# A selective scan on VectorE: each pair's product with C is issued one scan later

## The edit

The wait and the product of pair p, which stood behind the pair's second scan, become a function that is called between the two scans of pair p + 1. The product of pair 7 stays behind the last scan of its tile. Waits, operands and signals of every instruction are the same.

```diff
+                    def times_c(p):
+
+                        dve.wait_ge(s_sum, m * 8 + (ORDER_Y.index((p + 4) % 8) + 1 + (8 if p >= 4 else 0)))
+                        dve.wait_ge(s_scan, m * NS + (2 * p + 2 + 8))
+                        h2 = ps[:, HB + 2 * (p % 2):HB + 2 * (p % 2) + 2, :]
+                        tt_(g[:, p % 4, :, :], h2, rep[:, NS + 2 * p:NS + 2 * p + 2, :], ALU.mult).then_inc(s_g, 1)
+
                     for p in range(8):
                         scan(2 * p)
+                        if p:
+                            times_c(p - 1)
                         scan(2 * p + 1)
 
                         if p == 1 and early >= 1:
...
                         if K == LAST:
                             late_norm(j, p)
-
-                        dve.wait_ge(s_sum, m * 8 + (ORDER_Y.index((p + 4) % 8) + 1 + (8 if p >= 4 else 0)))
-                        dve.wait_ge(s_scan, m * NS + (2 * p + 2 + 8))
-                        h2 = ps[:, HB + 2 * (p % 2):HB + 2 * (p % 2) + 2, :]
-                        tt_(g[:, p % 4, :, :], h2, rep[:, NS + 2 * p:NS + 2 * p + 2, :], ALU.mult).then_inc(s_g, 1)
+                    times_c(7)
```

## What the kernel has to compute

```python
delta = jax.nn.softplus(dt @ Wdt.T + dt_bias)
def step(state, xs):
    d_t, B_t, C_t, u_t = xs
    dA = jnp.exp(d_t[..., None] * A)
    state = dA * state + (d_t * u_t)[..., None] * B_t[:, None, :]
    y_t = jnp.einsum('bdn,bn->bd', state, C_t)
    return (state, y_t)
_, ys = jax.lax.scan(step, init, xs)
y = jnp.swapaxes(ys, 0, 1) + u * D_param
y = y * jax.nn.silu(gate)
```

## Where the time went without the edit

| what | before |
|---|---|
| time, median of 3 runs | 3587.28 us (3586.81 to 3590.97) |
| the profiled execution's own time | 3582.38 us |
| its span | 3580.5 us |
| TensorE (PE) busy | 3125.9 us, 87% |
| VectorE (DVE) busy | 2565.3 us, 72% |
| ScalarE (ACT) busy | 1567.4 us, 44% |
| GpSimd (POOL) busy | 1807.8 us, 50% |
| mean granted TensorE clock | 0.943 of full speed |

### Profiler output for the unedited kernel

How to read it: one execution, slowest core, us unless ns; L and a number is a source line. 1 busy time by engine, 2 the same in 40 slices (tenths; PEclk the granted TensorE clock), 3 DMA queues, 4 the chain that set the end, 5 groups by cost and what they waited for, 6 DMA issues and landing times.

```text
span 3580.5 us, 30101 instructions
## 1 busy us (share of the span) xinstructions
PE 3125.9 (87%) x8668; PEld 1610.5 (45%) x8668; DVE 2565.3 (72%) x2715; ACT 1567.4 (44%) x2778; POOL 1807.8 (50%) x758
## 2 busy tenths in 40 slices
PE   3699999698899999889999998899999778677787
PEld 1344444585344445663444466544444323223375
DVE  2545643343999994559999935699998588888734
ACT  2232330343566663335666532366665333434221
POOL 6134110000888882028888810388887377777500
PEclk9899999898999999989999998899999889899898
DMA  8334300232011113331111133111111134234252
GB/s 219 62 69 92 72 21 24 96 100 70 25 45 45 45 50 112 125 123 40 45 44 43 45 136 112 58 45 45 45 46 57 42 101 150 89 103 130 85 179 77
DMA packets 98464, 278.72 MB, mean 78 GB/s; under 512 B 11142, under 2 KB 27072, under 8 KB 98240
## 3 DMA queue, kind: packets, MB, share of 16 engines
q1 hardware_dynamic: 89152, 243.99, 20.4%
q0 software_dynamic: 9216, 33.56, 4.8%
HBM read 239.76 MB, written 37.75 MB: 78 GB/s over the span
## 4 chain that ended last, share of the span: by engine, by line
PE 34%; DVE 26%; ACT 8%; issue 8%; DMA 3%; POOL 1%; ACTq 1%; DVEq 1%; POOLq 0%; SPq 0%
DVE l_ps L1810 17%; PE l_ps L1199 12%; PE l_ps L1362 11%; DVE l_g L1828 7%; PE l_ps L1335 4%; PE l_ps L1288 3%; PE l_ps L1212 3%; DMA l_ring<-in_w_out 2%; ACT l_ps L1582 2%; ACT L1483 1%; POOL l_dBu L1172 1%; ACT l_s L1437 1%; ACT l_spl L1439 1%; ACT l_taps L1449 1%; PE l_ps L1193 1%
## 5 line engine op out<-in xcount | busy, mean ns | idle before, releaser
L1172 POOL TENSOR_TENSOR l_dBu<-l_s,l_rep 128x2048 f32<-128x2048 f32 x256 | 1162.0, 4540 | 55.7 <-DVE l_ps L1810 55.4
L1335 PE MATMUL l_ps<-l_g,l_ident 128*128 128x512 f32 x1536 | 798.7, 646 | 177.9 <-DVE l_g L1828 176.2
L1582 ACT ACTIVATE l_ps<-l_s,l_cols 128x512 f32<-128x512 f32 x1024 | 678.2, 683 | 423.5 <-DVE l_g L1828 390.9
L1212 PE MATMUL l_ps<-l_xT,l_ring 128*128 128x512 f32 x1536 | 701.2, 595 | 3.4 <-ACT l_u L1483 3.4
L1828 DVE TENSOR_TENSOR l_g<-l_ps,l_rep 128x1024 f32<-128x1024 f32 x512 | 626.0, 1223 | 27.4
L1810 DVE TENSOR_TENSOR_SCAN l_ps<-l_ps,l_state,l_dBu 128x512 f32<-128x512 f32 x512 | 631.0, 1276 | 6.8 <-ACT l_ps L1582 6.2
L1810 DVE TENSOR_TENSOR_SCAN l_ps<-l_ps,l_dBu 128x512 f32<-128x512 f32 x512 | 598.7, 1215 | 0.2
L1335 PEld LDWEIGHTS l_ps<-l_g,l_ident 128*128 128x128 f32 x1536 | 304.7, 205 | 617.8 <-issue 382.7
L1212 PEld LDWEIGHTS l_ps<-l_xT,l_ring 128*128 128x128 f32 x1536 | 287.9, 190 | 384.4 <-issue 382.2
L1164 POOL TENSOR_TENSOR l_s<-l_s,l_u 128x512 f32<-128x512 f32 x64 | 81.6, 1275 | 728.1 <-DVE l_rep L1782 728.1
L1157 POOL TENSOR_TENSOR l_g<-l_g 128x512 f32<-128x512 f32 x256 | 325.0, 1270 | 51.0 <-DVE l_g L1828 40.8
(11 more groups left out here) (219 smaller groups left out, 3891.1 us busy)
## 6 DMA issues: line engine op xcount, KB each, us to landing
l_ring<-in_w_in SPq DMA_DIRECT2D x128, 512.0 KB, 3.5
l_ring<-in_w_out SPq DMA_DIRECT2D x64, 512.0 KB, 3.5
l_w_out_rows<-in_w_out SPq DMA_DIRECT2D x48, 512.0 KB, 3.7
gated_y<-l_u SPq DMA_DIRECT2D x64, 256.0 KB, 2.0
l_ring<-ffn_weights SPq DMA_DIRECT2D x32, 512.0 KB, 3.4
l_yr<-gated_y SPq DMA_DIRECT2D x48, 256.0 KB, 2.6
l_g<-in_scales SPq DMA_DIRECT2D x24, 512.0 KB, 4.3
residual<-l_H SPq DMA_DIRECT2D x16, 512.0 KB, 2.6
```

Source lines behind the costliest of these rows:

```text
L1172: nc.gpsimd.tensor_tensor(dBu[:, q % 2, :, :], du[:, par, :].unsqueeze(1).to_broadcast([P, 4, BANK]), rep[:, 4 * q:4 * q + 4, :], ALU.mult ...
L1212: ins = nc.tensor.matmul(ps[:, bank, :], ring[:, slot, P * k:P * k + P], xT[:, k, :], start=(k == 0), stop=(k == KT - 1))
L1335: ins = nc.tensor.matmul(ps[:, YB, :], ident[:], g[:, p % 4, n, :], start=(at_ == 0 and n == 0), stop=(at_ == 7))
L1582: nc.scalar.activation(ps[:, HB + n % 4, :], delta[:, par, :], ACT.Exp, scale=column(j, A_0 + n))\
```

## Timing with the edit

Change in run time: +1.3%.

| what | before | after |
|---|---|---|
| time, median | 3587.9 us (3586.81 to 3590.97) | 3633.03 us (3632.33 to 3635.43) |
| span of the profiled execution | 3580.5 us | 3630.5 us |
| TensorE (PE) busy | 3125.9 us | 3140.1 us |
| VectorE (DVE) busy | 2565.3 us | 2541.7 us |
| ScalarE (ACT) busy | 1567.4 us | 1572.7 us |

The ratio is 1.0126, with an interval of 1.0108 to 1.0143: the kernel became 45 us slower, where 23 us were forecast. Over the whole span clock and traffic did not change (mean granted TensorE clock 0.943 and 0.942, 278.72 MB both times).

What follows compares the result with a forecast made beforehand. The prediction took VectorE as all but full in the scan stages, with ScalarE's exponential of pair 2 limiting the moved scan. Its terms 25 - 8 + 6 gave +23 us, so 3610 us, range 3585 to 3630.

Steps and rivals of the forecast that it cites:

- The drain would be saved: Stage 1, between a pair's second scan and its product: 0.11 us idle per pair goes, about 0.5 us a tile.
- Stage 1 would gain 8 us: Stage 1: five pairs of a tile lose their drain, about 0.5 us a tile, 8 us in 16 tiles.
- In stages 0 and 2 the scan would wait 0.9 us for an exponential that the change does not move: Pair 2's scan, ready earlier, waits 0.9 us for ScalarE: +0.9 us in each of some 28 tiles, +25 us.
- Stage 3 would lose 6 us, 1.1 a tile less 0.5 of saved drain and partly absorbed: Stage 3, tiles where finish_y waits for TensorE: pair 1's product leaves the shadow of ScalarE's late exponential, +6 us.
- The way to the other side: Exponentials keep up in stages 0 and 2, 64 tiles each keep 0.5 us: 32 us gained, 3555 us; chance of faster 0.18.

## Afterwards

### Why the prediction was wrong

**Main cause.** VectorE's first scan of pair 2 (a tile is 16 scans in 8 pairs, 0 to 7, each pair with one product) now waits in nearly every tile for an exponential of ScalarE: its waits of that kind rose from 6.2 to 71.4 us over the kernel, and a steady tile of stages 0 and 2 from 29.08 to 30.70 us. That scan needs an exponential that stands at the end of a queue on ScalarE: two exponentials, whose banks the product of pair 7 of the tile before sets free, a table load and two SiLUs, of which the first reads TensorE's conv, a second table load and a softplus, which reads TensorE's dt product. So two loops from tile to tile meet at that scan, and the change made both longer than VectorE's own work of 29.08 us a tile.

The short loop goes through ScalarE's queue alone. From the product of pair 7 to the scan it was 8.67 us before (1224.97 to 1233.64), which VectorE filled with its own instructions, the product of pair 1 among them; ScalarE would have been ready after 8.46, some 0.21 us earlier (8.46 is what the stretch takes where the scan does wait, as below). The change takes that product, a slot of 1.13 us, out of this stretch and puts it behind the scan, so 1.13 - 0.21 = 0.92 us of waiting appear. With that product alone displaced the stretch was 8.46 us (1204.43 to 1212.89), the table load followed the exponential ahead of it with no wait, a tile took 29.99 us, and the kernel 1.0124 of the time before.

The long loop goes through TensorE: it gets to conv (the matmuls L1199 on l_up) and the dt product (L1199 on l_ssm) only after it has added up the product of pair 5, and VectorE issues that product a fixed number of instructions behind the first scan of pair 2. The change put two VectorE slots of 1.13 us into it, the product of pair 1 and one more scan ahead of the product of pair 5. In the changed kernel this loop is the longer one and sets the tile. Its links can be read from the timelines of both kernels in stage 0. Before:

```profile
1204.55 2.37 DVE L1810 TENSOR_TENSOR_SCAN l_ps<-l_ps,l_dBu 128x512 f32<-128x512 f32 x2
...
1217.95 1.23 DVE L1828 TENSOR_TENSOR l_g<-l_ps,l_rep 128x1024 f32<-128x1024 f32 x1
...
1219.23 1.98 PE L1335 MATMUL l_ps<-l_g,l_ident 128*128 128x512 f32 x4
...
1223.62 3.60 PE L1199 MATMUL l_ps<-l_up,l_taps 128*128 128x512 f32 x8
...
1224.97 1.23 DVE L1828 TENSOR_TENSOR l_g<-l_ps,l_rep 128x1024 f32<-128x1024 f32 x1
...
1227.94 1.28 ACT L1483 ACT_TABLE_LOAD   x1
```

After:

```profile
1219.56 1.23 DVE L1810 TENSOR_TENSOR_SCAN l_ps<-l_ps,l_dBu 128x512 f32<-128x512 f32 x1 [1.69 <-ACT l_ps L1582]
...
1235.25 1.21 DVE L1819 TENSOR_TENSOR l_g<-l_ps,l_rep 128x1024 f32<-128x1024 f32 x1
...
1236.51 1.98 PE L1335 MATMUL l_ps<-l_g,l_ident 128*128 128x512 f32 x4 [0.81 <-DVE l_g L1819]
...
1240.91 3.60 PE L1199 MATMUL l_ps<-l_up,l_taps 128*128 128x512 f32 x8
...
1244.66 1.28 ACT L1483 ACT_TABLE_LOAD   x1 [0.57 <-PE l_ps L1199]
```

| link | before | after |
|---|---|---|
| first scan of pair 2 to product of pair 5 | 13.40 us | 15.69 us |
| product of pair 5 to TensorE's sum of it | 1.28 us | 1.26 us |
| that sum to the end of conv | 7.99 us | 8.00 us |
| end of conv to the table load of the SiLU | 0.15 us (0.72 seen) | 0.15 us |
| table load to the first scan of pair 2 | 5.48 us (5.70 seen) | 5.48 us |
| sum | 28.30 us | 30.58 us |
| measured, a steady tile | 29.08 us | 30.70 us |

Each link is a difference of starts in the rows; the end of conv is its start plus 3.60 us. Two links of before, which had slack, are put at the length they have after; the scan of before that ends the last link is the one at 1233.64. After, the links are one closed round, so their sum is that tile's own time; the steady tiles take 30.67 and 30.74 us in turn. Before, the loop was 0.8 us shorter than VectorE's own work and so invisible. Two slots of 1.13 us on top of its 28.30 make 30.56. One slot makes 29.43, less than the short loop's 29.99, and so this loop did not bind where the product of pair 1 alone was displaced.

With the product of pair 5 alone put back, the table load had no wait for conv, the stretch from the product of pair 7 to the scan was again 8.46 us (1233.93 to 1242.39), tiles fell to 29.82 and 29.92 us and the kernel to 1.0055 of the time before, from 1.0126. So of the 1.62 us that a steady tile lost, 0.91 is what the short loop alone costs, and the long loop adds the rest.

**The drain would be saved: right.** A pair in the second half of a tile of stage 1 fell from 3.63 to 3.49 us, 0.14 where 0.11 was forecast, and VectorE's idle time ahead of the products fell from 27.4 to 4.1 us over the whole kernel.

**Stage 1 would gain 8 us: wrong, it lost 2.4.** Two early tiles of that stage, 30.44 and 30.37 us long before, did take 0.48 and 0.40 us less, near the 0.5 forecast. From the fifth tile on the scan waited for the exponential there too, for 1.04 to 1.20 us, and a tile took 30.50 us on average against 30.02. With the product of pair 1 or that of pair 5 alone put back the stage took 443.59 and 443.74 us, 6.3 and 6.2 less than before: the saving is there, and the late exponential eats it.

**In stages 0 and 2 the scan would wait 0.9 us for an exponential that the change does not move: the step that failed.** The wait was 1.54 us in the tile shown, a tile lost 1.62 us and not 0.9, and the two stages 34.5 us and not 25. The 0.9 is right for the product of pair 1 by itself: with that alone displaced the scan waited 0.85 us and a tile lost 0.91. But the exponential's time was taken as fixed from one tile of before, while the SiLU ahead of it reads conv, and conv comes behind a product that the change made a scan later. In the trace after, ScalarE idles 0.57 us for conv ahead of the table load, and 0.72 in every other tile; before, the load followed the exponentials at once.

That a lighter ScalarE does not help was seen when two table loads of 1.28 us each were taken out of each tile: the changed kernel then still took 48 us more than the kernel before without its two, and a tile 30.44 us, because ScalarE stood idle for 2.27 us ahead of the softplus in front of the exponential, waiting for TensorE's dt product. The Trainium skill says of this (PSUM — Partial Sum Buffer, Engine vs sequencer instructions) that the queues of ScalarE, VectorE and GpSimd are strict FIFO; the trace agrees: there the exponential's banks were free at 1209.24 us, yet it started at 1211.59, behind a softplus it does not read.

**Stage 3 would lose 6 us, 1.1 a tile less 0.5 of saved drain and partly absorbed: too small.** It lost 16.7. In 11 of 15 tiles finish_y, VectorE's step that takes the previous tile's sum from TensorE, waits for TensorE there, before and after. Before, the product of pair 1 ran in the shadow of ScalarE's softplus and exponential, and the scan waited 0.47 us:

```profile
3118.88 0.75 DVE L1732 SCALAR_TENSOR_TENSOR l_u<-l_u,l_cols,l_ps 128x512 f32<-128x512 f32 x1 [6.86 <-PE l_ps L1335]
...
3119.54 1.22 DVE L1828 TENSOR_TENSOR l_g<-l_ps,l_rep 128x1024 f32<-128x1024 f32 x1
...
3121.23 2.62 DVE L1810 TENSOR_TENSOR_SCAN l_ps<-l_ps,l_state,l_dBu 128x512 f32<-128x512 f32 x2 [0.47 <-ACT l_ps L1582]
```

After, the scan waits 1.61 us and the product follows it, 1.14 us lost:

```profile
3160.44 0.75 DVE L1732 SCALAR_TENSOR_TENSOR l_u<-l_u,l_cols,l_ps 128x512 f32<-128x512 f32 x1 [8.11 <-PE l_ps L1335]
...
3162.80 1.29 DVE L1810 TENSOR_TENSOR_SCAN l_ps<-l_ps,l_state,l_dBu 128x512 f32<-128x512 f32 x1 [1.61 <-ACT l_ps L1582]
...
3163.99 1.21 DVE L1819 TENSOR_TENSOR l_g<-l_ps,l_rep 128x1024 f32<-128x1024 f32 x1
```

So the 1.1 us was right, in 11 tiles: VectorE's wait for the exponential grew from 5.6 to 17.7 us in this stage. The drains were saved as well: its idle time ahead of the products fell from 8.5 to 1.1 us, and its busy time by 9.2 us. The term that the forecast put at nothing is a growth of finish_y's wait for TensorE: from 65.2 to 86.8 us, which took the saving back and more. With the product of pair 1 alone displaced that wait was 72.7 us, the exponential's 19.7, and the stage lost 20.9 us; with it alone put back they were 86.3 and 5.2 us, and the loss was 6.5. So that wait grew most where the other products came a scan later. Why is not shown: the granted clock in this stage was also lower in these three kernels (0.88, against 0.90 before), and no run held the two apart.

**The way to the other side** was that the exponentials keep up and 32 us are gained. They did not keep up: the first scan of pair 2 waited 1.5 to 1.7 us for one in every steady tile of these stages.

**What stays open.** With the product of pair 1 put back and the others displaced, tiles of stage 0 still took 30.30 us, where one slot in the long loop makes only 29.43. The trace shows the loop closed there too, with a wait of 0.72 us of the table load for conv, and a new wait of 0.51 us inside it, between pairs 2 and 3, where ScalarE's softplus lies between two exponentials; no run took that wait apart. Nor was a kernel run with both products, of pairs 1 and 5, put back. In stage 3 the growth of finish_y's wait is unexplained.

### What to carry to other kernels

When an engine looks full (VectorE was busy for 98% of stage 0) and another is close behind (TensorE, 96%), follow one dependence all the way round from a tile to the same place in the next and add up its links: a loop that is 0.8 us shorter than the tile shows in no wait, and yet leaves room for less than one moved instruction. A product, a copy or any small operation that stands right ahead of a wait may be covering it; moving it behind the wait costs its whole slot less the little slack there was (here 1.13 us less 0.21). Where two loops meet at one instruction, shortening the one uncovers the other: each product put back alone brought a part of the loss back, and neither all of it. And when a change makes one engine's results later, the time at which another engine answers, read from the trace of before, isn't a constant of the sum.

### What the runs showed of the hardware

A VectorE product that reads what the scan in front of it writes costs more than its wait shows: before, the product started 0.03 us behind the end of the scan it reads (1828.15 + 2.46 to 1830.64), while after, behind an unrelated scan, it starts 0.08 us ahead of that scan's end (1814.22 + 2.45 to 1816.59). The Trainium skill (VectorE: DVE Perf Modes, The DRAIN you can't avoid) says that the next operation doesn't start until the pipe is empty, and that one which is not held starts earlier; by these rows the independent product starts before the recorded end of the scan in front, and the one that waits for that scan's signal behind it, 0.11 us apart.
